# Three buffers for gathered expert rows, added one head group later in VectorE's order

**Profile.** The page is one execution under the profiler, slowest core; times in us unless marked ns, Lnnn a source line. Parts: engine busy times, 40 slices in busy tenths (PEclk is TensorE's granted clock), DMA queues, the critical chain, the costliest instruction groups (busy, mean ns, idle before and its releaser), DMA issues. The chain is left out here.

```text
span 744.5 us, 12551 instructions
## 1 busy us (share of the span) xinstructions
PE 649.2 (87%) x3480; PEld 440.3 (59%) x3481; DVE 447.5 (60%) x1331; ACT 267.6 (36%) x597; POOL 332.8 (45%) x418
## 2 busy tenths in 40 slices
PE   5999798782899999999999999999979459689685
PEld 4744465551577777777777777777754225344333
DVE  6599687773377767777777777777421342343431
ACT  2332365552122222222222222222238256648360
POOL 1033599996333333333333333333307664746550
PEclk9999899997799999999999999999999689979796
DMA  7574379886733526243444435223429986733230
GB/s 240 167 152 105 114 229 263 262 261 187 220 107 92 180 91 176 97 149 121 131 142 116 154 109 164 92 93 91 108 73 248 258 209 173 215 108 113 80 105 28
DMA packets 79497, 112.16 MB, mean 151 GB/s; under 512 B 12023, under 2 KB 66263, under 8 KB 76727
## 3 DMA queue, kind: packets, MB, share of 16 engines
q1 hardware_dynamic: 66559, 80.09, 36.7%
q0 software_dynamic: 10704, 29.24, 14.3%
q10 hardware_dynamic: 2176, 2.10, 0.8%
HBM read 79.77 MB, written 31.52 MB: 149 GB/s over the span
## 5 line engine op out<-in xcount | busy, mean ns | idle before, releaser
L897 POOL DMA_INDIRECT xg<-xn_dram,slot_token x127 | 120.2, 947 | 240.3 <-PE bank L909 230.3
L917 PE MATMUL bank<-w_gu,exT 128*128 x508 | 174.1, 465 | 0.0
L933 PE MATMUL bank<-w_dn,ehT 88*128 x508 | 131.1, 380 | 1.3 <-ACT ehT L982 1.1
L1036 DVE CUSTOM_DVE_ANT_0 junk<-bank,mask 128x512 bf16<-128x512 f32 (+3 forms) x256 | 117.5, 483 | 0.0
L933 PEld LDWEIGHTS bank<-w_dn,ehT 88*128 88x128 f32 x508 | 93.9, 189 | 31.8 <-issue 11.8
L917 PEld LDWEIGHTS bank<-w_gu,exT 128*128 128x128 f32 x508 | 92.7, 192 | 30.3 <-issue 1.2
L1173 POOL DMA_INDIRECT gath<-slots_y_dram,cidx x96 | 93.2, 971 | 28.7 <-issue 24.4
L987 ACT ACTIVATE esilu<-bank 128x176 f32<-128x176 f32 x127 | 40.3, 317 | 175.4 <-PE bank L917 175.4
L982 ACT ACTIVATE ehT<-bank 88x256 f32<-88x256 f32 x127 | 48.1, 379 | 111.7 <-PE bank L926 111.7
L1014 DVE TENSOR_TENSOR eh<-bank,esilu 128x176 f32<-128x176 f32 x127 | 43.4, 342 | 66.5 <-ACT esilu L987 65.8
L1287 ACT ACTIVATE pt<-bank 128x512 f32<-128x512 f32 x128 | 70.8, 624 | 22.3 <-PE bank L1208 10.9
(11 more groups left out here) (146 smaller groups left out, 851.9 us busy)
## 6 DMA issues: line engine op xcount, KB each, us to landing
slots_y_dram<-ey SPq DMA_DIRECT2D x127, 128.0 KB, 1.7
front<-qk_parts_dram SPq DMA_DIRECT2D x120, 128.0 KB, 3.1
qk_parts_dram<-front SPq DMA_DIRECT2D x24, 256.0 KB, 2.7
w_dn<-in_down_w_dram SPq DMA_DIRECT2D x4, 1408.0 KB
w_gu<-in_gate_w_dram SPq DMA_DIRECT2D x16, 352.0 KB, 3.9
w_gu<-in_up_w_dram SPq DMA_DIRECT2D x16, 352.0 KB, 4.3
q_second<-qk_parts_dram SPq DMA_DIRECT2D x24, 128.0 KB
k_second<-qk_parts_dram SPq DMA_DIRECT2D x24, 128.0 KB
```

Source lines behind the costliest of these rows:

```text
L897: pool.indirect_dma_start(out=xg[:, j % XB, :], out_offset=None, in_=shared.xn_dram, in_offset=bass.IndirectOffsetOnAxis(ap=slot_token[:, ...
L917: mm = pe.matmul(psGU[b][:, 0:2 * M].rearrange("p (g m) -> p g m", g=2), xT[:, b, k, :], w_gu[:, :, bass.ds(e, 1), k, :].rearrange("p g e ...
L933: mm = pe.matmul(psY[:, 0:D], hT[:, j % 2, k, :], w_dn[:, bass.ds(e, 1), k, :].rearrange("p e n -> p (e n)"), start=(k == 0), stop=(k == 1))
L1036: ins = dve.tensor_tensor_reduce(junk[:, n % 3, i * w:(i + 1) * w], bk[:, i * w:(i + 1) * w], mask[:, SEQ - w:SEQ], 1.0, NEG, ALU.add, ALU ...
```

**Timings so far.**

| | before |
|---|---|
| time, median of 3 runs (lowest to highest) | 747.34 us (746.63 to 748.4) |
| profiled execution, its own time | 746.26 us |
| span of the profiled execution | 744.5 us |
| busy over the span: PE, DVE, ACT, POOL | 649.2, 447.5, 267.6, 332.8 us |
| busy from 567 to 744 us: PE, DVE, ACT, POOL | 131.12, 62.22, 88.62, 97.57 us |

**Reference program.**

```python
xn = _layernorm(x, axis=-1)                        # x: 4 x 512 x 256
x = x + attention(xn, Wq, Wk, Wv, Wo) + ffn(xn, ...)
...
# ffn: each token goes to 6 of 32 experts
combine = jnp.zeros((T, E)).at[jnp.arange(T)[:, None], topk_idx].add(topk_w)
eo = jnp.einsum('etm,emh->eth', jax.nn.silu(g) * u, down_w)
routed = jnp.einsum('te,eth->th', combine, eo)
return (routed + shared).reshape(b, s, h)
...
# attention: 16 heads of 16 columns, causal
scores = jnp.einsum('bhqd,bhkd->bhqk', q, k) / np.sqrt(HEAD_DIM)
attn = jax.nn.softmax(jnp.where(causal, scores, -jnp.inf), axis=-1)
out = jnp.einsum('bhqk,bhkd->bhqd', attn, v)
return out.transpose(0, 2, 1, 3).reshape(B, S, 256) @ Wo.T
```

**Patch.**

`gath`, `base` and the copied indices get three buffers (`GB`) in place of two, with semaphores to match; `gather(t)` and `load_base(t)` wait until tile `t - 3` is added, not `t - 2`. VectorE in its step `g` adds the experts of tile `g - 1`, not `g`.

```diff
-    BUFS = 2
+    BUFS, GB = 2, 3
...
-        gath = sb("gath", [P, 2, TOPK, D])
-        base = sb("base", [P, 2, D])
+        gath = sb("gath", [P, GB, TOPK, D])
+        base = sb("base", [P, GB, D])
...
-        idx = sb("cidx", [P, 2, TOPK], U32)
+        idx = sb("cidx", [P, GB, TOPK], U32)
...
             def load_base(t):
-                wait(sp, combined, t - 1)
-                sp.dma_start(base[:, t % 2, :], shared.shared_y[t * P:(t + 1) * P, :]).then_inc(base_in[t % 2], 16)
+                wait(sp, combined, t - GB + 1)
+                sp.dma_start(base[:, t % GB, :], shared.shared_y[t * P:(t + 1) * P, :]).then_inc(base_in[t % GB], 16)
...
             def gather(t):
-                b = t % 2
-                wait(pool, combined, t - 1)
+                b = t % GB
+                wait(pool, combined, t - GB + 1)
...
                 if j == 0:
-                    dve.wait_ge(base_in[t % 2], 16 * (t // 2 + 1))
-                    dve.wait_ge(gathered[t % 2], 16 * TOPK * (t // 2 + 1))
+                    dve.wait_ge(base_in[t % GB], 16 * (t // GB + 1))
+                    dve.wait_ge(gathered[t % GB], 16 * TOPK * (t // GB + 1))
...
                 if r == 2 and b >= 1:
                     add_attention(b - 1, 1)
-                if g < NT:
+                if 1 <= g <= NT:
                     for j in range(TOPK):
-                        add_experts(g, j)
+                        add_experts(g - 1, j)
```

More of the change, by code:

```diff
@@ L1108, in attention_block @@
         a_turned, aT_ready, wo_done, added = (sem(s) for s in ("a_turned", "aT_ready", "wo_done", "added"))
-        base_in = [sem(f"base_in{b}") for b in range(2)]
-        gathered = [sem(f"gathered{b}") for b in range(2)]
+        base_in = [sem(f"base_in{b}") for b in range(GB)]
+        gathered = [sem(f"gathered{b}") for b in range(GB)]
         cidx_ready = sem("cidx_ready")
@@ L1334, in add_experts @@
                     dve.wait_ge(combine, n_combine[0])
-                ins = dve.scalar_tensor_tensor(out=a, in0=gath[:, t % 2, j, :], scalar=topw[:, t, j:j + 1],
-                                               in1=base[:, t % 2, :] if j == 0 else a, op0=ALU.mult, op1=ALU.add)
+                ins = dve.scalar_tensor_tensor(out=a, in0=gath[:, t % GB, j, :], scalar=topw[:, t, j:j + 1],
+                                               in1=base[:, t % GB, :] if j == 0 else a, op0=ALU.mult, op1=ALU.add)
                 if j == TOPK - 1:
```

**Predicted.** It took GpSimd, about 8.2 us a tile, as the slower side, standing still with TensorE in the attention stage. From 747.3 us it took 28.9 us of waits, added 6 left: 724.4, stated 724.5 us, 8 in 10 between 717 and 733.

**After the run.** The edit saved 3.9% of the run time.

| | before | after |
|---|---|---|
| time, median of 4 runs side by side | 746.99 us | 717.66 us (716.79 to 718.13) |
| ratio to before, 95% interval | | 0.9609 [0.9582, 0.9637] |
| span of the profiled execution | 744.5 us | 716.3 us |

What follows compares the result with a forecast made beforehand.

Steps and rivals of the forecast that it cites:

- What bounds the stage: Attention stage, last 180 us: GpSimd, the slower side at about 8.2 us a tile, stood still with TensorE, 28.9 us.
- The role of the third buffer: Gathers in the attention stage: the third buffer lets the gather go ahead; no size of its own.
- The rest of the waits: GpSimd's copies into `vpad`: 6 us of 28.9 us stay, in the first batch and some 1 us in each later one.
- The end: From the last tile's adds at 723.67 to the last addition: 18 us, stays as it is.
- The sum: Whole kernel: 747.3 - 28.9 + 6 = 724.4 us, stated as 724.5 us.
- The other side: Attention stage: gathers only land later, later batches bound by TensorE at the same pace; about 750 us, chance of slower 0.03.
- the ring: Attention stage: TensorE waits for normalisation behind newest adds and their gather; GpSimd's `vpad` copy, ahead of next gather, for TensorE.

**Why the prediction was right, and what it mis-sized.**

The measured cause: with the changed order of VectorE alone the kernel took 0.9646 of the time before (718.81 us beside 744.5 us), with the third buffer alone 1.0002 (745.45 us). Nearly the whole gain comes from the order, because it keeps GpSimd running: GpSimd's waits for TensorE fell from 28.9 to 4.6 us in the profile, and a kernel that keeps the old order but frees GpSimd by a third `vpad` buffer took 0.9642 (720.24 us).

- *What bounds the stage.* The prediction said that TensorE stood behind a normalisation, that behind the newest tile's adds, and that GpSimd, the slower side at about 8.2 us a tile, stood along with it. This holds. After the change GpSimd's copies come 8.1 to 8.4 us apart from 621 us on, and the last tile's first gather starts at 687.72 us in place of 714.51. This is 26.8 us earlier: 24.3 us of waits at the copy, the only wait for a free gather buffer (1.4 us, and none after), and 1.3 us because the whole stage began earlier in this profile (GpSimd's clearing of `vpad` at 554.55 in place of 555.85), less 0.2 us in the small. The change does nothing ahead of that stage, so I count the 1.3 us as spread between executions, and no forecast of the change could include it: the kernel with the order alone began it at 555.39, and the one with the buffers alone, which gained nothing, at 553.65. The last tile's first gather, before and after:

```profile
714.51 1.05 POOL L1173 DMA_INDIRECT gath<-slots_y_dram,cidx  x1 [0.27 <-POOL cidx L1170]
```

```profile
687.72 0.97 POOL L1173 DMA_INDIRECT gath<-slots_y_dram,cidx  x1 [0.27 <-POOL cidx L1170]
```

- *The role of the third buffer.* The prediction gave it a part ("the third buffer lets the gather go ahead"). It is not needed for the gain, or only for the 0.4% of the time by which the two ratios differ within their intervals: with two buffers and the new order GpSimd waits 4.2 us for a free one, but then hardly waits at the copy, and the profiled span is 716.3 us with either. This is the step that failed, though it carried no term of the sum.
- *The rest of the waits, put at 6 us.* It was 4.6 us, 2.3 us at either of two copies in the first batch, and nothing of the 1 us that was put down for each later batch. The stop comes from a slow landing there: the first batch's last adds before the transposes started 8.1 us after the gathers' issue had ended (591.57 to 599.63), with the DMA engines full, where 3 to 6 us were assumed and the kernel before took 4.9 us (594.00 to 598.89). From that issue's end to the freed copy it was 610.55 - 591.57 = 19.0 us and not 14 to 17.
- *The end, said to stay at 18 us.* It fell from 17.52 to 15.87 us. VectorE's order before had two normalisations behind the last tile's adds with a transpose by TensorE between them; in the new order the first of the two comes ahead of the adds, and only one is left. With the order alone the end took 713.08 - 697.18 = 15.90 us, and with the buffers alone 738.61 - 720.97 = 17.64 us, so this 1.7 us, too, is the order's.
- *The sum.* 747.3 - 28.9 + 6 = 724.4 us was forecast, against 717.66 us. Of the 6.7 us of difference the profiles place 1.4 us in the waits that stayed (4.6 against 6), 1.4 us in the wait for a buffer that was left out of the sum, 1.7 us in the end, and 1.3 us in the earlier start of the stage; the rest of 0.9 us is within what medians and single profiles differ by. All four go the same way, so the time came out at the low end of the stated 717 to 733 us.
- *The other side.* It was feared that gathers would land later, with later batches bound by TensorE at the old pace. The first half occurs in the first batch (8.1 us to landing), and costs only the two waits of 2.3 us. TensorE is near, but faster than the old pace: with five gathers a tile in place of six, 20 us less work for GpSimd, the kernel got only 4 to 6 us faster. A later batch then took 31.3 us in place of some 33, and GpSimd waited 20.2 us for TensorE, 13.7 us of it in the first batch, where the load of `base` was late.
- *TensorE's clock, which the prediction left out.* Around a long stop the granted clock fell: 0.66 from 645 to 660 us before the change, and 0.50 from 655 to 659, right behind a stop of 8.16 us; the four transposes that ended that stop took 1.13 us, and the same four in a batch without a stop 0.74 us at 1.00. With the stops of the later batches gone the clock was 1.00 from 615 to 690 us. So a part of what a stop cost is this slower stretch behind it. No run separates that part; the kernel with a third `vpad` buffer lost the later stops as well.

The Trainium skill, "Perfetto Trace Analysis", section "DMA Instruction — SWDGE (GPSIMD)", says that the end shown for such an instruction is when the descriptors have been generated and not when the data has moved. The trace agrees: the last gather of the changed kernel is shown as 0.94 us from 694.31, and the adds that wait for it start at 697.18. The Trainium skill, "DMA: Bandwidth & Descriptors", section "Anatomy of one DMA — SWDGE (gpsimd) path", fits 2.0 us plus bytes / 436e3; by that an estimate for 128 KB is 2.3 us. The chain of waits of the changed kernel shows 2.78 us from the last gather's start to landing where the DMA engines are nearly idle, and 8.92 us in the first batch where they are full, so the estimate is 0.5 us short in the quiet stretch and far off in the full one:

```profile
590.62 8.92 DMA gath<-slots_y_dram,cidx
...
694.31 2.78 DMA gath<-slots_y_dram,cidx
```

**What to carry to other kernels.**

When an engine with a fixed order works for two streams, put the step that others wait for ahead of the step that waits for a late transfer, and follow the ring all the way round: the wait on TensorE (7.87 us at one stop) looked like the loss, but the loss was counted on the engine with the least slack, GpSimd, one link further on. This ring could be cut at either of two links, and a deeper buffer helped only at the link that waited: the wait for a gather buffer was 1.4 us in all and a third buffer there alone gave nothing (ratio 1.0002), while a third buffer at the copy, which waited 28.9 us, gave 3.6%, the same within the intervals as the 3.5% of the new order alone. Before taking more work off the engine that now bounds, look at how full the next one is.

**What was unexpected.**

With 20 us less of indirect gathers the first stop of TensorE ended at the same time (603.31 against 603.46 us), since another transfer, the 128 KB of `base`, was then the late one: VectorE waited 9.7 us for it in the first batch, and it took 16.6 us to land. In the changed kernel such a load took 4.9 to 15.0 us to land when issued between 560 and 640 us, median 7.3 us, with the DMA engines full until about 607 us. Whether `base` or the operand loads ahead of it would have to move to end this stop wasn't tried.
